# Attention inside a gated cross-attention block: where one group's text results are scaled, and the order inside step eleven

### Which function is being tuned?

```python
q = rms_norm(linear(layernorm(x), q_w, q_b), norm_q_w)      # 4 batches x 512 rows, 16 heads of 32
k, v = ...          # from 1344 text rows of the context, per batch
k_img, v_img = ...  # from 257 image rows
img_x = attention(q, k_img, v_img)     # softmax over the image rows
txt_x = attention(q, k, v)             # softmax over the text rows
x = x + tanh(g_xattn[0]) * linear(txt_x + img_x, o_w, o_b)
x = x + tanh(g_ffn[0]) * moe(layernorm(x))   # 8 experts, top 2, and a shared expert
```

### What does the change do?

The product of ot with the image sums leaves VectorE's step 2 and stands in step 9 behind two of that step's units; the product of rt stays in step 2, now behind four units. The queue that stores the product of rt waits for one signal fewer. In step 11 TensorE issues the third score ahead of the last two text weighings, and ScalarE takes that score's exponential ahead of its copy of bank 6 into ot. VectorE adds its half of tile 7 ahead of the reduction of the text maxima of the next group.

```diff
--- before.py
+++ after.py
@@ -922,7 +922,7 @@
             if 1 <= G < NG:
                 rt = rt2[:, pG % 2, :]
                 if kt == 3:
-                    sp.wait_ge(d_img, 2 * pG + 2)
+                    sp.wait_ge(d_img, 2 * pG + 1)
                     sp.dma_start(Td, rt[0:128:32, :]).then_inc(s_den, 16)
                 if kt == 4:
                     sp.wait_ge(s_den, 112 * pG + 16)
@@ -1076,8 +1076,6 @@
                 weigh(G, 0, 0, 128, True, False)
             if 3 <= kt < 11:
                 weigh(G, kt - 2, 0, 128, False, False)
-            if kt == 11:
-                text_end(G)
             if kt == 12:
                 both_halves_of_10(G)
                 if more:
@@ -1087,6 +1085,8 @@
                     ra += 1
             place(2)
             scored(2)
+            if kt == 11:
+                text_end(G)
             place(3)
             scored(3)
             place(4)
@@ -1164,7 +1164,7 @@
             for j in range(4):
                 if G < NG:
                     exps(G, kt, j)
-                    if kt == 11 and j == 1:
+                    if kt == 11 and j == 2:
                         txt_weighed(G)
                     if kt == 12 and j == 1 and G + 1 < NG:
                         act_rows_high(G + 1, BANKS_RA[(rows_ra(G + 1) - 65) % 3])
@@ -1244,6 +1244,10 @@
             dve.wait_ge(d_add, 4 * G + (1 if kt == 8 else 2))
             dve.tensor_tensor(sacc[:, h], sacc[:, h], P[slot(G, kt)][:, h], ALU.add).then_inc(d_add, 1)
 
+        def text_scaled():
+            ot = ot2[:, pG % 2, :]
+            dve.tensor_tensor(ot, ot, ps[:, 7, :], ALU.mult).then_inc(d_img, 1)
+
         for step in range(NSTEP):
             G, kt = divmod(step, NKT)
             pG = G - 1
@@ -1257,6 +1261,8 @@
                 dve.wait_ge(s_den, 112 * pG + 32)
                 dve.reciprocal(rc[:], rc[:]).then_inc(d_inv, 1)
             if G == NG - 1 and kt > 2:
+                if kt == 9:
+                    text_scaled()
                 if kt < 11:
                     sum_of_last(kt - 1)
             elif kt == 1 and 1 <= G < NG:
@@ -1269,20 +1275,22 @@
                 dve.tensor_tensor(oi[:], ps[:, 6, :], rt2[:, pG % 2, :], ALU.mult).then_inc(d_oi, 1)
                 units(G + 1, upto[2], sum(plan[2:]))
             elif kt == 2 and 1 <= G < NG:
-                units(G + 1, at, upto[2] - at)
+                units(G + 1, at, upto[4] - at)
                 dve.wait_ge(p_tot, 5 * pG + IMAGE_TOTAL)
-                dve.tensor_tensor(ot2[:, pG % 2, :], ot2[:, pG % 2, :], ps[:, 7, :], ALU.mult).then_inc(d_img, 1)
-                units(G + 1, upto[2], upto[4] - upto[2])
                 dve.wait_ge(d_oi, G)
                 dve.tensor_tensor(rt2[:, pG % 2, :], rt2[:, pG % 2, :], ps[:, 7, :], ALU.mult).then_inc(d_img, 1)
                 units(G + 1, upto[4], sum(plan[4:]))
                 if G == NG - 1:
                     sum_of_last(1)
+            elif kt == 9 and G:
+                units(G + 1, at, upto[2] - at)
+                text_scaled()
+                units(G + 1, upto[2], sum(plan[2:]))
             elif kt == 11:
                 units(G + 1, at, sum(plan))
+                add_half_of_7(G)
                 if more:
                     dve_text_maxima(G + 1, ra)
-                add_half_of_7(G)
                 add_to_sum(G, 8, slice(0, 4))
             elif kt == 12:
                 add_to_sum(G, 9, slice(0, 2))
```

### Where does the old version spend its time?

The page is one execution under the profiler, slowest core; times in us unless marked ns, Lnnn a source line. Parts: engine busy times, 40 slices in busy tenths (PEclk is TensorE's granted clock), DMA queues, the critical chain, the costliest instruction groups (busy, mean ns, idle before and its releaser), DMA issues. The chain is left out here.

```text
span 1753.4 us, 24722 instructions
## 1 busy us (share of the span) xinstructions
PE 1692.5 (97%) x8694; PEld 1110.5 (63%) x8694; DVE 1210.7 (69%) x2250; ACT 821.3 (47%) x1521; POOL 879.3 (50%) x328
## 2 busy tenths in 40 slices
PE   6999999999999999999999999997999999999999
PEld 4888878884444445444544444444777778888777
DVE  6776677668888887888878888775555454443555
ACT  4443332236666654666556666661321355554221
POOL 3221311116766664777736667710514466766542
PEclk9999999999999999999999999999999999999999
DMA  9556759547555552455455554211312488886533
GB/s 325 159 165 194 230 175 221 184 142 196 139 137 149 147 144 54 134 141 149 126 134 135 148 120 109 92 59 41 132 37 106 140 277 262 277 256 226 156 115 96
DMA packets 198603, 273.04 MB, mean 156 GB/s; under 512 B 30968, under 2 KB 128008, under 8 KB 197964
## 3 DMA queue, kind: packets, MB, share of 16 engines
q1 hardware_dynamic: 192928, 254.61, 49.3%
q0 software_dynamic: 5120, 16.78, 2.8%
q10 hardware_dynamic: 432, 0.07, 0.0%
HBM read 198.15 MB, written 106.18 MB: 174 GB/s over the span
## 5 line engine op out<-in xcount | busy, mean ns | idle before, releaser
L1136 ACT ACTIVATE P<-ps 128x512 f32<-128x512 f32 (+1 forms) x832 | 444.2, 596 | 259.4 <-PE ps L997 212.7
L641 DVE TENSOR_REDUCE mp<-ps 128x1 f32<-128x448 f32 x768 | 428.8, 615 | 76.5 <-PE ps L443 76.4
L443 PE MATMUL ps<-Kst,Qst 96*128 96x448 f32 (+1 forms) x1024 | 383.4, 389 | 5.8 <-DVE mp L641 5.6
L1352 POOL TENSOR_TENSOR sacc<-sacc,P 128x2048 f32<-128x2048 f32 x90 | 379.6, 4218 | 13.2 <-ACT P L1136 0.4
L997 PE MATMUL ps<-Qst,Kst 100*128 100x512 f32 (+1 forms) x832 | 322.5, 408 | 8.6 <-ACT P L1136 8.3
L443 PEld LDWEIGHTS ps<-Kst,Qst 96*128 96x128 f32 x1024 | 192.5, 188 | 213.3 <-DVE mp L641 142.2
L952 PE MATMUL ps<-P,Vg 128*32 128x512 f32 (+2 forms) x1664 | 216.0, 603 | 0.4 <-ACT P L1136 0.3
L823 POOL TENSOR_TENSOR cl<-craw,ch 128x1024 fp32r<-128x1024 f32 (+2 forms) x26 | 61.9, 2379 | 284.8 <-ACT ch L550 284.8
L997 PEld LDWEIGHTS ps<-Qst,Kst 100*128 100x128 f32 (+1 forms) x832 | 152.0, 185 | 69.2 <-ACT P L1136 43.5
L49 PE MATMUL ps<-W,ch 128*128 128x512 f32 (+1 forms) x408 | 162.5, 398 | 0.0
L51 PE MATMUL ps<-W,cl 128*128 128x512 f32 (+1 forms) x408 | 159.7, 391 | 0.0
(11 more groups left out here) (241 smaller groups left out, 3086.8 us busy)
## 6 DMA issues: line engine op xcount, KB each, us to landing
gur<-in_w_gate_up SPq DMA_DIRECT2D x23, 1024.0 KB, 7.5
Kst<-KHd SPq DMA_DIRECT2D x56, 320.0 KB, 4.8
Vd<-vf SPq DMA_DIRECT2D x50, 256.0 KB, 2.4
craw<-in_ctxT SPq DMA_DIRECT2D x24, 512.0 KB, 4.5
KHd<-sth SPq DMA_DIRECT2D x24, 512.0 KB, 3.5
KLd<-stl SPq DMA_DIRECT2D x24, 512.0 KB, 4.8
dnr<-in_w_down SPq DMA_DIRECT2D x23, 512.0 KB, 4.0
xg<-Xg SPq DMA_DIRECT2D x23, 512.0 KB, 7.7
```

The source lines that it names most:

```text
L443: pe.matmul(ps[:, bank, 0:c1 - c0], Qst[G % 3][0:96, j, 128 * qt:128 * qt + 128], Kst[G % 2][0:96, j, c0:c1], start=True, stop=True).then_ ...
L641: dve.reduce_max(out, ps[:, bank, 0:c1 - c0], AX.X).then_inc(d_ra, 1)
L1136: act.activation(P[slot(G, kt)][:m, j, :], ps[:m, 2 + (e - 1) % 3, :], ACT.Exp, scale=SCALE).then_inc(a_exp, 1)
L1352: pool.tensor_tensor(sacc[:, h], (P[slot(G, 0)] if kt == 1 else sacc)[:, h], P[slot(G, kt)][:, h], ALU.add).then_inc(g_sum, 1)
```

### How fast was the old version?

| what | value |
|---|---|
| median of 3 runs | 1752.35 us (1751.94 to 1752.84) |
| the profiled execution's own time | 1754.72 us |
| its span | 1753.4 us |
| TensorE busy | 1692.5 us (97%) |
| VectorE busy | 1210.7 us (69%) |
| GpSimd busy | 879.3 us (50%) |
| ScalarE busy | 821.3 us (47%) |
| ot times image sums, VectorE, x15 | 676 to 687 ns each, 453.7 to 1142.6 us |
| ot copied from bank 6, ScalarE, x16 | 597 to 602 ns each, 437.2 to 1179.2 us |

### Did it help?

The kernel needs nearly the same time, 0.46% less.

The kernel with the change took 1744.87 us in the median (five runs, 1743.58 to 1745.68) against 1752.35 us before; the ratio is 0.9954, with a 95% interval from 0.9943 to 0.9965. That is 6.1 to 10.0 us less. The forecast was 1749.4 us, between 1746.0 and 1752.0.

What follows compares the result with a forecast made beforehand. GpSimd's additions were taken to bound steps 2 to 10, then VectorE's chain. Only the half of tile 7 counted: 15 x 0.2 = 3.0 us off 1752.35 us, giving 1749.4 us, between 1746.0 and 1752.0.

Steps and rivals of the forecast that it cites:

- Bounds: Ordinary group: GpSimd's six additions, 26.03 us, bound steps 2 to 10; VectorE's chain bounds from the end of step 11's units.
- The product out of step 2, counted as 0: Step 2: removing the 0.68 us product of ot only lets TensorE and VectorE run further ahead of GpSimd; 0 gain.
- The product into step 9, counted as 0: Step 9: the added 0.68 us lands ahead of a VectorE idle time of 0.89 us and is absorbed; 0.
- The half of tile 7 ahead of the maxima, 0.2 us a group: After step 11's units: maxima fit the 0.13 us gap before tile 8, the half starts earlier; about 0.2 us a group.
- The third score ahead of the text copy, counted as 0: Step 11: the moved work is off the chain, since step 12's exponentials wait for tile 8 anyway; 0.
- The other side: Step 9 bank hold-up costs 0.3 us a group, later text copy another 0.2: about 1757 us; slower by over 0.2%, chance 0.06.
- The sum: Over 15 groups: 15 x 0.2 = 3.0 us saved, all from the half of tile 7; every other term 0.

### Why was the prediction wrong, point by point?

The change took 7.5 us off (ratio 0.9954, interval 0.9943 to 0.9965), and I had forecast 3.0 us. The direction was right; the time lay below the range. The main cause of the outcome is a sum of two savings a group of about equal size, of which I counted one. The product of ot leaves step 2: moved alone, it took 2.23 us off 14 group periods (0.21 us off an ordinary group). The half of tile 7 ahead of the maxima, together with the new order of scores, took 3.25 us off (0.24 us off an ordinary group). Together they took 5.44 us, and 2.23 + 3.25 = 5.48. A unit below is a product of TensorE for the next group's score maxima, with VectorE's reduction that empties its bank.

- **Bounds.** I took GpSimd's six additions, 26.03 us without a gap, as the one bound of steps 2 to 10, and VectorE's chain from the end of the units as the bound behind it. The second part held for the start of step 12's exponentials; behind them TensorE's transposes of the maxima were nearly as late. The first was too simple: the end of the units was not set by GpSimd alone, but also by TensorE's stream of scores, units and weighings, which made up none of a delay from step 3 to step 10.
- **The product out of step 2, counted as 0. This is the step that failed.** I argued that TensorE and VectorE would only run further ahead of GpSimd. The product stood among the units, between the second and the third of step 2, and VectorE's timeline shows it at that place: product at 752.45 us, the third unit's reduction at 753.04 us. The Trainium skill says of VectorE's queue that it is strictly first in, first out (TensorE: Matmul & The Clock Gate, section "Architectural detail: the array is 16× 32×32, not 1× 128×128"), and the trace agrees. So the second unit of step 3, which takes the same bank as the third of step 2, found it unread, and TensorE began the next weighings 0.54 us later, seen from GpSimd's first addition. It carried this delay unchanged to step 10. There a wait for an exponential held back by GpSimd swallowed part of it, and about 0.22 us a group came through to the end of the units. With the product moved alone the ordinary period was 47.33 us in place of 47.54 us (means of ten groups). I should have seen the row of TensorE's idle time in step 3, "0.27 <-DVE mp L641", followed by a stream without idle time.
- **The product into step 9, counted as 0.** This held, though the idle time that took it in was not the one of 0.89 us that I had named but the one ahead of it, which shrank from 0.79 us to 0.20 us; that of 0.89 us stayed. With the product in step 5 the 14 periods were the same to 0.01 us. So it counted that it left step 2, and not in which of these two steps it went; other steps were not tried. A likely reason, not tested: TensorE's weighing takes 1.06 us in each of the steps 4 to 10, and VectorE stands idle for some tenths in most of them; step 2 has no weighing, and it had two products.
- **The half of tile 7 ahead of the maxima, 0.2 us a group.** The size was right for the full change: the half, and the addition of tile 8 behind it, began 0.24 us earlier against the end of the last unit. Swapped alone it brought only 0.15 us a group (690.26 against 692.36 us over 14 periods).
- **The third score ahead of the text copy, counted as 0.** Right alone in the ordinary groups (692.50 against 692.36 us over 14 periods), wrong in company. Step 12's exponentials do wait for tile 8. Behind them, though, ScalarE's copy of the row maxima needs TensorE's transposes, and those stand behind the text weighings, the text copy and a score that needs the third exponential. Before, the transposes ended at 786.54 us and the copy began at 786.76 us, 0.22 us of slack. Once VectorE's chain is 0.24 us shorter, that slack is used up: with the half first alone the copy began 0.03 us after the transposes ended. With the old score order in the full change the 14 periods took 688.59 us in place of 686.92 us, so the order is worth 1.67 us there. In the last group it brought 0.57 us by itself (43.74 in place of 44.31 us, from the product of the image results to the reciprocals). Every other kernel with the new order took 43.74 to 43.76 us there, and the kernel with the rest of the change but the old order 44.34 us.
- **The other side.** I gave as the strongest way to a slower kernel that the product would hold up banks in step 9 and the text copy delay the text sums. Neither showed as a loss in the groups.
- **The sum.** 14 periods explain 5.44 us, group 14 from its first addition on and the last group 1.01 us (0.44 + 0.57): 6.45 us, where the forecast had 3.0. Of the 3.45 us between them the product in step 2 is 2.2 us, the rest of step eleven 0.45 us (3.25 against 14 x 0.2), and the end 0.8 us (1.01 against 0.2). The remaining 1.0 us up to the difference of the medians is inside the interval, and I leave it open.

### What carries over to other kernels?

An engine that runs without a gap for 26 us does not make everything beside it free: look at where the stream beside it next meets it, and how much of a delay is still left there. For an in-order engine that empties banks for another, ask in which stretch the other one actually waited for a bank; the same 0.68 us cost 0.21 us an ordinary group in step 2 and nothing in steps 5 or 9. An edit that is worth nothing alone can be worth 0.12 us a group (1.67 us over 14) once its neighbour has shortened the parallel chain, so slack on the second-longest chain (0.22 us here) belongs in the sum.

### What did the runs show of the hardware that I had not expected?

Instructions of VectorE and GpSimd took longer where they met in the last group, in which VectorE alone does the additions. Timelines of VectorE and of GpSimd before the change:

```profile
1156.72 2.29 DVE L1238 TENSOR_TENSOR sacc<-sacc,P 128x2048 f32<-128x2048 f32 x1
...
1159.11 3.42 DVE L1238 TENSOR_TENSOR sacc<-sacc,P 128x2048 f32<-128x2048 f32 x1
```

```profile
1159.08 1.29 POOL L1360 TENSOR_TENSOR oi<-oi,ot 128x512 f32<-128x512 f32 x1 [17.60 <-DVE sacc L1238]
```

After it, rows of VectorE and then GpSimd in the same group:

```profile
1152.82 2.29 DVE L1238 TENSOR_TENSOR sacc<-sacc,P 128x2048 f32<-128x2048 f32 x1
...
1165.12 5.58 DVE L1238 TENSOR_TENSOR sacc<-sacc,P 128x2048 f32<-128x2048 f32 x2
```

```profile
1165.38 3.18 POOL L1368 TENSOR_TENSOR oi<-oi,ot 128x512 f32<-128x512 f32 x1 [30.18 <-DVE ot L1249]
```

The addition that took 2.29 us took 3.42 us while GpSimd's 1.29 us instruction, begun 0.03 us ahead of it, read SBUF. After the change that instruction came elsewhere, and the same addition (1152.82 us) took 2.29 us. GpSimd began 0.26 us behind another VectorE addition, and its own instruction took 3.18 us, where it takes 1.27 us in an ordinary group. The Trainium skill (SBUF — State Buffer, section "Who interferes with whom") says that a VectorE instruction with two SBUF inputs and a GpSimd instruction that reads SBUF exclude each other, and that the one issued first goes first. The lengths agree: 3.42 - 2.29 = 1.13 us is close to GpSimd's instruction. It cost nothing that could be seen here: from the product of the image results to the reciprocals the full change took 43.74 us, as did the kernel with the new score order alone.

The other surprise was the granted clock. In the profiled execution of the kernel with the half of tile 7 first alone, TensorE's granted clock was 0.55 from 1140 to 1150 us, and 1.00 in the same stretch of the kernel before:

```profile
1140.00:1150.00 10.00, 10.00 (x40) 3.27 (x40) 6.47 (x5) 5.21 (x10) 0.23 (x1) 0.55 0.29 109
```

The columns are the stretch and its length, the busy times of TensorE, its weight loads, VectorE, ScalarE and GpSimd, then the granted clock, the share of DMA and GB/s. From the product of the image results to the reciprocals that execution took 47.85 us, and the kernel before 44.31 us, although the edit leaves the instructions of this stretch alone. By single microseconds the clock was 1.00 (2.4 GHz) up to 1138 us, 0.50 (1.2 GHz) from 1139 to 1148 us and 1.00 again from 1149 us. TensorE was busy for 0.69 of each microsecond from 1135 to 1137 us and for all of the time from 1137 us until the clock rose; in the kernel before it was busy for 0.71 to 0.87 of each from 1136 to 1139 us, and the clock stayed at 1.00. Why it fell in the one execution stays open. That execution took 1755.13 us against a median of 1751.02 us. This is why the periods of the ordinary groups, and not single times, decide above.
